# Padding in pieces of two experts, TensorE on warm-up products until the last stage, output bias on the residual rows

## The chip, the cores and the metric

One NeuronCore of a Trainium2 chip runs the whole program. The metric is the device time of one execution in microseconds (us). Engines are named as in the profile: PE (TensorE), DVE (VectorE), ACT (ScalarE), POOL (GpSimd), SP (SyncE, which issues most transfers).

## The reference

One transformer block over 4096 tokens of width 256: causal attention on the normalised input with a residual, then a mixture of 8 experts (top 2) on the normalised result with a second residual.

```python
x = L0_attn_x                                   # (1, 4096, 256), float32
x = x + attn(_layernorm(x), Qw, Kw, Vw)         # causal, scale 1/16
# ffn on _layernorm(x):
h = xn @ W_in + b_in
probs = softmax(h @ W_gate + b_gate)            # 8 experts
route = the two largest probs of a token, made to sum to 1
eout_e = relu(h @ W1[e] + b1[e]) @ W2[e] + b2[e]   # hidden 1024
x = x + (sum_e route_e * eout_e) @ W_out + b_out
```

## The kernel before, in words

Every engine runs its own program in order; semaphores join them. A float32 product is made of three float32r products of high and low parts (`mm3`, lines 37 to 41), so DVE and ACT split every operand in two: ACT casts the high part, DVE subtracts to get the low one.

**Attention stage.** The order of all its work is one list, `plan` (`make_plan`, lines 54 to 147, and the insertions at 185 to 194), and each engine walks the list and does its part of each item. Query tiles are 128 rows (`NT` = 32), x is loaded and normalised in pairs of tiles (`ln1`, `xT`, `qm`, `v`), and for query tile i come scores (`qk`), the maximum (`mx`), exponentials (`ex`), transposes (`tp`), products with V (`pv`) and the division with the residual (`fin`, lines 1265 to 1276), whose result is stored to DRAM as `x_after_attention`. Beside that, for units u of two tiles (`ln2`, `fT`, `t`, `route`, `pre`, `place`), the stored rows are loaded again (`ld2`, lines 566 to 573), normalised, multiplied by W_in, routed, and scattered by POOL into `routed_rows` in DRAM, a region of 4352 rows for each expert (lines 680 to 691).

Since an expert's tiles of 256 rows are read whole, the regions are first filled with padding rows (`fill`, lines 502 to 508): fill u writes 256 rows in each of the 8 experts' regions, 2056 KB in one transfer, 17 fills in all, and one small pad tile. SP issues fills 0 and 1 and the pad tile ahead of the plan (lines 522 to 525) and fill k + 2 at item `("xT", k)`, behind the load of x pair k + 2 (lines 527 to 532). POOL waits for fill u before it scatters unit u (line 684), and DVE waits for the scatters of unit u - 1 at `("t", u, 0)` (line 1280). Semaphore `padded[u % 2]` counts fills.

SP's queue is in order: at `mx` it loads residual rows, at `fin` it waits for DVE and stores the result.

**Expert stage.** 39 tiles of 256 routed rows (`tile` on PE 1043 to 1063, on DVE 1386 to 1415, on ACT 817 to 830; `load` on SP 582 to 606; `store` on POOL 694 to 705). On PE a tile is four quarters of the first layer into `ps_h`, then 32 products of the second layer into two PSUM banks `ps_e[p][0]` and `ps_e[p][1]`, one for each half of 128 rows, interleaved by h. Then DVE evicts both halves (bias line 1410, low part line 1414), and POOL scatters both halves to `expert_rows` in token order (line 703). Near the end SP loads W_out, b_out and all rows of `x_after_attention` into `xall` (lines 613 to 619).

**Last stage.** SP waits for all scatters (line 629) and loads two experts' rows of each token for 16 pairs of token tiles (`yt`, 512 KB each, eight ahead). For each pair ACT weighs one expert's rows (line 852), DVE adds the other's (line 1435), PE transposes (line 1084), ACT and DVE split (lines 864, 1451), PE multiplies by W_out, with b_out as a product of two rows ahead of it (line 1096), and DVE adds the residual rows (line 1461) for the store. Between the expert stage and this one PE has 16 and 20 warm-up products on `ident` (`keep_warm`, lines 260 to 263, called at 1073 and 1075):

```python
            keep_warm(pe, ps_x, 16)
            keep_warm(pe, ps_c[0], 20)
            for h in range(NH + 1):
                if h < NH:
                    pe.wait_ge(moe_done, h + 1)
```

The bias rows need constants from POOL (lines 709 to 713), a cast on ACT (842 to 844) and a split on DVE (1442).

## Time and profile before

| | |
|---|---|
| median of 3 runs | 1096.66 us (1095.91 to 1100.21) |
| the profiled execution | 1100.15 us, of it 1098.3 us span |
| mean granted clock of TensorE in it | 0.98 |
| PE busy | 1056.5 us, 96% |
| DVE busy | 884.7 us, 81% |
| ACT busy | 546.9 us, 50% |
| POOL busy | 196.5 us, 18% |

The profile is of one execution. Times in it run from the start of the span. A row of the engines' work in order of time gives start, duration, engine, line, operation, output <- inputs, and in brackets how long the engine had been idle before and what ended that. The granted clock is a share of 2.4 GHz: 1.00 or 0.50 at any moment, and in between where a stretch holds some of each. A busy PE is one that has products in flight, at either clock.

### The profile page before, as it was taken

The page shows a single profiled execution, that of the slowest core. Times are in us where ns is not written, and L with a number is a line of the kernel's source. Part 1 is how long each engine was busy: PE and PEld are TensorE (multiplying, and loading weights), DVE is VectorE, ACT ScalarE, POOL GpSimd, SP SyncE. Part 2 cuts the span into 40 slices and gives each one's busy share as a digit, 9 for nine tenths or more (in the row PEclk, how much of TensorE's full clock was granted, in tenths as well). Part 3 has the DMA queues.
Part 4 walks back from the last instruction along what each step waited for, and adds up shares of the span by engine and source line. Part 5 has one row for each costly group of instructions (what it writes and reads, how often), then busy time and mean ns, then how long its engine had stood idle before and what let it go on. Part 6 is the DMA issues. An engine that isn't in the chain of part 4 may idle for free.

```text
span 1098.3 us, 20832 instructions
## 1 busy us (share of the span) xinstructions
PE 1056.5 (96%) x6867; PEld 952.3 (87%) x6867; DVE 884.7 (81%) x2346; ACT 546.9 (50%) x1214; POOL 196.5 (18%) x253
## 2 busy tenths in 40 slices
PE   6979999999999999999868999999999999999988
PEld 5868888888888888888767999999999999999967
DVE  4769887778777777776678899999999999999656
ACT  2334344444443444444443666665665665665443
POOL 1001110111110111111111222322322322322200
PEclk9789999999999999999999999999999999999979
DMA  9846433234133131010405676677677667677584
GB/s 311 277 150 201 151 110 114 86 130 134 45 112 107 39 125 40 26 43 30 135 25 195 214 245 236 214 243 241 215 239 242 213 227 254 209 233 252 168 297 164
DMA packets 130244, 183.72 MB, mean 167 GB/s; under 512 B 15039, under 2 KB 94724, under 8 KB 130182
## 3 DMA queue, kind: packets, MB, share of 16 engines
q1 hardware_dynamic: 123366, 166.12, 46.3%
q0 software_dynamic: 6816, 16.83, 4.4%
q8 instruction: 33, 0.54, 0.2%
q14 instruction: 29, 0.24, 0.1%
HBM read 121.62 MB, written 63.12 MB: 168 GB/s over the span
## 4 chain that ended last, share of the span: by engine, by line
PE 86%; DVE 5%; DMA 4%; issue 2%; ACT 1%; SPq 1%; POOL 0%; POOLq 0%; DVEq 0%; ACTq 0%
PE ps_e L1059 12%; PE ps_o L1034 10%; PE ps_e L1061 6%; PE ps_h L39 6%; PE ps_h L40 6%; PE ps_h L41 6%; PE ps_s L39 6%; PE ps_s L41 5%; PE ps_s L40 5%; PE ps_o L1036 5%; PE ps_t L1019 5%; PE ps_m L39 2%; PE ps_m L40 2%; PE ps_m L41 2%; DMA w1r<-in_L_ffn_W_dram 1%
## 5 line engine op out<-in xcount | busy, mean ns | idle before, releaser
L1059 PE MATMUL ps_e<-w,midTh 128*128 128x512 f32 x624 | 225.2, 400 | 4.1 <-DVE midTl L1392 4.1
L736 ACT ACTIVATE mid<-ps_h,b1s 128x256 f32<-128x256 f32 x312 | 131.8, 478 | 173.2 <-PE ps_h L41 169.2
L1061 PE MATMUL ps_e<-w,midTl 128*128 128x256 f32 x624 | 176.9, 283 | 0.0
L703 POOL DMA_INDIRECT expert_rows<-esb,eidx x78 | 103.0, 1321 | 348.8 <-DVE esb L1414 336.2
L1059 PEld LDWEIGHTS ps_e<-w,midTh 128*128 128x128 f32 x624 | 118.1, 189 | 29.9 <-DVE midTl L1392 4.4
L783 ACT ACTIVATE scores<-scores,negm 128x512 f32<-128x512 f32 (+2 forms) x144 | 98.8, 687 | 90.5 <-DVE negm L1256 90.5
L1061 PEld LDWEIGHTS ps_e<-w,midTl 128*128 128x128 f32 x624 | 118.2, 189 | 0.0
L1250 DVE CUSTOM_DVE_ANT_0 scores<-ps_s,causal 128x512 f32<-128x512 f32 (+2 forms) x144 | 92.9, 645 | 30.5 <-PE ps_s L41 20.4
L1392 DVE TENSOR_TENSOR midTl<-mid,midTh 128x512 fp32r<-128x512 f32 x156 | 108.1, 693 | 5.3
L1034 PE MATMUL ps_o<-V,PT0h 128*128 128x512 f32 x272 | 104.6, 417 | 7.2 <-DVE PT0l L1263 7.2
L688 POOL DMA_INDIRECT routed_rows<-trow,slot x64 | 63.7, 995 | 230.2 <-DVE slot L1343 215.9
L1034 PE MATMUL ps_o<-V,PT1h 128*128 128x512 f32 x256 | 97.3, 412 | 0.3 <-DVE PT1l L1263 0.2
L39 PE MATMUL ps_h<-xrTh,w11h 128*128 128x256 f32 x320 | 90.8, 284 | 0.0
L39 PE MATMUL ps_h<-xrTh,w10h 128*128 128x256 f32 x304 | 87.1, 286 | 3.6 <-ACT mid L736 3.5
L41 PE MATMUL ps_h<-xrTh,w11l 128*128 128x256 f32 x320 | 90.1, 282 | 0.0
L40 PE MATMUL ps_h<-xrTl,w11h 128*128 128x256 f32 x320 | 90.1, 282 | 0.0
L1390 DVE CAST midTh<-mid 128x512 fp32r<-128x512 f32 x156 | 66.2, 425 | 26.3 <-ACT mid L736 26.3
L40 PE MATMUL ps_h<-xrTl,w10h 128*128 128x256 f32 x304 | 86.2, 284 | 0.0
L41 PE MATMUL ps_h<-xrTh,w10l 128*128 128x256 f32 x304 | 86.1, 283 | 0.0
L792 ACT CAST PT0h<-ps_t 128x512 fp32r<-128x512 f32 (+2 forms) x72 | 40.4, 561 | 90.4 <-PE ps_t L1019 90.1
L1019 PE MATMUL ps_t<-ident,scores 128*128 128x128 f32 x528 | 81.8, 274 | 0.5 <-ACT scores L783 0.5
L792 ACT CAST PT1h<-ps_t 128x512 fp32r<-128x512 f32 (+3 forms) x72 | 38.7, 537 | 82.8 <-PE ps_t L1019 82.8
(224 smaller groups left out, 2825.3 us busy)
## 6 DMA issues: line engine op xcount, KB each, us to landing
scores<-in_L_ffn_W_dram SPq DMA_DIRECT2D x38, 1024.0 KB, 5.2
routed_rows<-pad SPq DMA_DIRECT2D x17, 2056.0 KB, 10.3
w1r<-in_L_ffn_W_dram SPq DMA_DIRECT2D x19, 1024.0 KB, 5.2
w2r<-in_L_ffn_W_dram SPq DMA_DIRECT2D x19, 1024.0 KB, 7.6
xr<-routed_rows SPq DMA_DIRECT2D x39, 257.0 KB, 2.7
yt<-expert_rows SPq DMA_DIRECT2D x16, 512.0 KB, 5.0
b2s<-in_L_ffn_b_dram SPq DMA_DIRECT2D x39, 128.0 KB
xn<-in_L_attn_x_dram SPq DMA_DIRECT2D x16, 256.0 KB, 3.4
```

Of the source, the lines that this page charges most:

```text
L39: pe.matmul(out, w[0], m[0], start=start, stop=False)
L40: pe.matmul(out, w[0], m[1], start=False, stop=False)
L41: return pe.matmul(out, w[1], m[0], start=False, stop=stop)
L703: pool.indirect_dma_start(yk, bass.IndirectOffsetOnAxis(ap=eidx[p][:, s:s + 1], axis=0), esb[p][:, s, :], None, bounds_check=K2 * S - 1, o ...
L736: r = nc.scalar.activation(mid[:, h, :], ps_h[q % 2][:, k * TS:(k + 1) * TS], ACT.Relu, bias=b1s[p][:, h:h + 1])
L783: nc.scalar.activation(p, p, ACT.Exp, bias=negm[:, i:i + 1], scale=SCALE, accum_out=lsum[:, i, c:c + 1]).then_inc(exp_done, 1)
L1019: last = pe.transpose(ps_t[g % 2][:, k * P:(k + 1) * P], scores[:, g % NS, k * P:(k + 1) * P], ident[:])
L1034: pe.matmul(ps_o[i % 2][:], ph, V[:, kt].rearrange("p k d -> p (k d)"), start=(kt == 0), stop=False)
L1059: pe.matmul(ps_e[p][s][:], mh, w2[wp][:, h].rearrange("q k d -> q (k d)"), start=(h == 0), stop=False)
L1061: last = pe.matmul(ps_e[p][s][:, 0:D], ml, w2[wp][:, h, 0, :], start=False, stop=(h == HC - 1))
L1250: dve.tensor_tensor_reduce(scores[:, g % NS, 0:w], ps_s[g % 2][:, 0:w], mask, 1.0, NEG, ALU.add, ALU.max, mxs[:, i, c:c + 1]).then_inc(sco ...
L1392: dve.tensor_tensor(midT[1][:, at, :], mid[:, at, :], f32(midT[0][:, at, :]), ALU.subtract).then_inc(mid_lo, 1)
```

## The change

1. `fill(n)` writes the padding of unit n // 4 for two experts only: 68 pieces of 514 KB, and the pad tile as a 69th. They are issued at the `mx` and `fin` items of the plan: none at the first 9 of these, one at each of the next 27, two at each of the rest until all are out. Nothing is issued ahead of the plan or at `xT`. `padded` counts pieces.
2. PE's last tile does the second layer for the first half of the rows, then for the second; DVE evicts and POOL scatters the halves one by one. The low part of W_out is made between them.
3. PE has 24 warm-up products instead of 20, then waits for the first `yt` load, then has 8 more.
4. b_out is loaded as 128 rows and DVE adds it to `xall` in four parts (`add_bias`), one ahead of the last tile's eviction, three behind it. The bias product and its constants go.

```diff
+    FE = 2
+    FP = E // FE
+    pieces, n = {}, 0
+    for k, it in enumerate([it for it in plan if it[0] in ("mx", "fin")]):
+        due = 0 if k < 9 else 1 if k < 36 else 2
+        pieces[it] = range(n, min(n + due, FP * (NH + 1) + 1))
+        n += len(pieces[it])
...
-            def fill(u):
-
-                if u >= 2:
-                    sp.wait_ge(padded[u % 2], 16 * (u // 2))
-                sp.dma_start(xs[0:E * REGION, :].rearrange("(e u p a) d -> u p e (a d)", e=E, a=2, p=P)[u],
-                             pad[:].rearrange("p a d -> p (a d)").unsqueeze(1).to_broadcast([P, E, 2 * ROW]))\
+            def fill(n):
+
+
+                u, e = n // FP, n % FP * FE
+                if n % FP == 0 and u >= 2:
+                    sp.wait_ge(padded[u % 2], 16 * FP * (u // 2))
+                sp.dma_start(xs[0:E * REGION, :].rearrange("(e u p a) d -> u p e (a d)", e=E, a=2, p=P)
+                             [u, :, e:e + FE, :],
+                             pad[:].rearrange("p a d -> p (a d)").unsqueeze(1).to_broadcast([P, FE, 2 * ROW]))\
                   .then_inc(padded[u % 2], 16)
...
-            fill(0)
-            fill(1)
-            sp.dma_start(xs[E * REGION:E * REGION + TS, :].rearrange("(p a) d -> p a d", p=P),
-                         pad[:]).then_inc(pad_tile, 16)
             for it in plan:
+                for n in pieces.get(it, ()):
+                    fill(n) if n < FP * (NH + 1) else fill_pad_tile()
                 if it[0] == "xT" and it[1] + 2 < NH:
 
                     sp.wait_ge(misc_full, job[it] + 1)
                     load_x(it[1] + 2)
-                if it[0] == "xT" and it[1] + 2 <= NH:
-                    fill(it[1] + 2)
...
-            sp.dma_start(bo_raw[:, 0, :], rows_bcast(b_out, 2)).then_inc(wo_in, 16)
-            sp.wait_ge(bo_zero, 1)
-            sp.dma_start(bo_raw[1:2, 1, :], rows_bcast(b_out, 1)).then_inc(wo_in, 16)
+            sp.dma_start(bo[:], rows_bcast(b_out, P)).then_inc(bo_in, 16)
...
-                    pool.wait_ge(padded[u % 2], 16 * (u // 2 + 1))
+                    pool.wait_ge(padded[u % 2], 16 * FP * (u // 2 + 1))
...
-                pool.wait_ge(e_out, t + 1)
                 for s in range(2):
+                    pool.wait_ge(e_out, t + 1 + (s if last else 0))
                     pool.indirect_dma_start(
...
-            pool.memset(bo_raw[:, 1, :], 0.0).then_inc(bo_zero, 1)
-            pool.iota(bo_sign_i[:], pattern=[[0, 1]], base=1, channel_multiplier=-2).then_inc(bo_const, 1)
-            pool.memset(ones_raw[:], 1.0)
-            pool.wait_ge(bo_const, 1)
-            pool.tensor_copy(bo_sign[:], bo_sign_i[:]).then_inc(bo_const, 1)
...
-            nc.scalar.copy(bo_hi[:], bo_raw[:, 0, :]).then_inc(wo_hi, 1)
-            act.wait_ge(bo_const, 2)
-            nc.scalar.copy(ones_row[:], ones_raw[:]).then_inc(wo_hi, 1)
...
+            def second(p, wp, q, halves):
+
+                for h in (2 * q, 2 * q + 1):
+                    for s in halves:
+                        mh, ml = (m[:, h, s * P:(s + 1) * P] for m in midT)
+                        pe.matmul(ps_e[p][s][:], mh, w2[wp][:, h].rearrange("q k d -> q (k d)"),
+                                  start=(h == 0), stop=False)
+                        last = pe.matmul(ps_e[p][s][:, 0:D], ml, w2[wp][:, h, 0, :], start=False,
+                                         stop=(h == HC - 1))
+                return last
+
...
+                    if last_tile:
+                        last = second(p, wp, q, (0,))
+                    else:
+                        last = second(p, wp, q, (0, 1))
                 last.then_inc(e_full, 1)
+                if last_tile:
+                    for q in range(HQ):
+                        last = second(p, wp, q, (1,))
+                    last.then_inc(e_full, 1)
...
-            keep_warm(pe, ps_c[0], 20)
+            keep_warm(pe, ps_c[0], 24)
+            pe.wait_ge(y_in[0], 16)
+            keep_warm(pe, ps_c[0], 8)
...
-                    pe.matmul(ps_y[k % NR][:], ones_row[:], bo[:].rearrange("k t d -> k (t d)"),
-                              start=True, stop=False)
...
+            def add_bias(g):
+
+                at = slice(g * XG, (g + 1) * XG)
+                dve.tensor_tensor(xall[:, at, :], xall[:, at, :],
+                                  bo[:].unsqueeze(1).to_broadcast([P, XG, D]), ALU.add).then_inc(xall_done, 1)
+
...
+                if last:
+                    dve.wait_ge(bo_in, 16)
+                    dve.wait_ge(xall_in, 16 * (NT // XG))
+                    add_bias(0)
                 if not head:
                     dve.wait_ge(e_stored[p], 32 * half(t))
-                dve.wait_ge(e_full, t + 1)
-                for s in range(2):
-                    r = dve.tensor_tensor(esb[p][:, s, :], ps_e[p][s][:, 0:D], b2s[p][:], ALU.add)
-                r.then_inc(e_half, 1)
-                dve.wait_ge(e_half, t + 1)
-                for s in range(2):
-                    r = dve.tensor_tensor(esb[p][:, s, :], ps_e[p][s][:, D:2 * D], esb[p][:, s, :], ALU.add)
-                r.then_inc(e_out, 1)
+                for part, halves in enumerate(((0,), (1,)) if last else ((0, 1),)):
+                    dve.wait_ge(e_full, t + 1 + part)
+                    for s in halves:
+                        r = dve.tensor_tensor(esb[p][:, s, :], ps_e[p][s][:, 0:D], b2s[p][:], ALU.add)
+                    r.then_inc(e_half, 1)
+                    dve.wait_ge(e_half, t + 1 + part)
+                    for s in halves:
+                        r = dve.tensor_tensor(esb[p][:, s, :], ps_e[p][s][:, D:2 * D], esb[p][:, s, :], ALU.add)
+                    r.then_inc(e_out, 1)
+                    if last and part == 0:
+                        dve.wait_ge(wo_hi, 1)
+                        dve.tensor_tensor(wo[1][:], wor[:], f32(wo[0][:]), ALU.subtract).then_inc(wo_lo, 1)
...
-            dve.wait_ge(wo_hi, 3)
-            dve.tensor_tensor(wo[1][:], wor[:], f32(wo[0][:]), ALU.subtract).then_inc(wo_lo, 1)
-            dve.scalar_tensor_tensor(bo[:], f32(bo_hi[:]).unsqueeze(1).to_broadcast([2, 2, D]), bo_sign[:, 0:1],
-                                     bo_raw[:, 1, :].unsqueeze(1).to_broadcast([2, 2, D]),
-                                     ALU.mult, ALU.add).then_inc(bo_done, 1)
+            for g in range(1, NT // XG):
+                add_bias(g)
             weigh(0)
...
                     if k == 0:
-                        dve.wait_ge(xall_in, 16 * (NT // XG))
+                        dve.wait_ge(xall_done, NT // XG)
```

## Rows read from the trace of the kernel before

**Rows 1.** The page, part 1: busy time, share of the span, instructions.
```profile
PE 1056.5 (96%) x6867; PEld 952.3 (87%) x6867; DVE 884.7 (81%) x2346; ACT 546.9 (50%) x1214; POOL 196.5 (18%) x253
```
**Rows 2.** Stretches of the start: length, busy (instructions) by engine, PEclk, DMA share, GB/s.
```profile
24.00:28.00 4.00, 0.00 (x0) 0.00 (x0) 2.80 (x13) 1.75 (x6) 0.00 (x0) 0.87 1.06 379
28.00:32.00 4.00, 3.73 (x15) 3.67 (x16) 3.35 (x13) 0.87 (x3) 0.00 (x0) 0.50 1.07 378
...
40.00:44.00 4.00, 3.83 (x25) 3.45 (x24) 2.23 (x7) 1.17 (x2) 0.00 (x0) 0.92 0.53 178
```
**Rows 3.** DVE's work in order of time, at the start.
```profile
18.23 0.69 DVE L1149 TENSOR_TENSOR xTl<-ps_m,xTh 128x512 fp32r<-128x512 f32 x1 [0.56 <-ACT xTh L754]
23.64 0.75 DVE L1129 BATCH_NORM_STATS2 stats<-xn 128x6 f32<-128x256 f32 x2 [4.72 <-DMA xn<-in_L_attn_x_dram]
...
41.66 0.69 DVE L1149 TENSOR_TENSOR QT0l<-ps_m,QT0h 128x512 fp32r<-128x512 f32 x1 [1.80 <-ACT QT0h L754]
...
60.00 0.75 DVE L1129 BATCH_NORM_STATS2 stats<-xn 128x6 f32<-128x256 f32 x2 [5.32 <-DMA xn<-x_after_attention]
...
69.15 0.69 DVE L1250 CUSTOM_DVE_ANT_0 scores<-ps_s,causal 128x512 f32<-128x512 f32 x1 [1.24 <-PE ps_s L41]
```
**Rows 4.** SP's issues in order of time, at the start.
```profile
6.79 1.20 SPq L506 DMA_DIRECT2D routed_rows<-pad  x2
...
12.76 1.20 SPq L499 DMA_DIRECT2D xn<-in_L_attn_x_dram  x1
...
47.83 0.49 SPq L506 DMA_DIRECT2D routed_rows<-pad  x1
48.95 0.36 SPq L572 DMA_DIRECT2D xn<-x_after_attention  x1
```
**Rows 5.** The page, part 6: issues, KB each, median us to landing.
```profile
routed_rows<-pad SPq DMA_DIRECT2D x17, 2056.0 KB, 10.3
...
xn<-in_L_attn_x_dram SPq DMA_DIRECT2D x16, 256.0 KB, 3.4
```
**Rows 6.** PE's work in order of time, between the last two stages.
```profile
1040.44 4.63 PE L263 MATMUL ps_c<-ident 128*128 128x128 f32 x40
...
1052.05 0.79 PE L1096 MATMUL ps_y<-bo,ones_row 2*128 2x512 f32 x1 [0.69 <-DVE midTl L1451]
```
**Rows 7.** Stretches of the end, columns as in rows 2.
```profile
1033.00:1034.00 1.00, 1.00 (x8) 0.87 (x7) 0.48 (x1) 0.29 (x2) 0.00 (x0) 1.00 0.07 17
...
1047.00:1048.00 1.00, 0.00 (x0) 0.00 (x0) 0.04 (x1) 0.91 (x2) 0.00 (x0) 0.78 1.06 404
...
1052.00:1061.00 9.00, 8.95 (x35) 7.42 (x35) 4.38 (x9) 2.90 (x7) 0.00 (x0) 0.50 0.86 305
```
**Rows 8.** DVE's work in order of time, at the end.
```profile
1037.14 0.76 DVE L1410 TENSOR_TENSOR esb<-ps_e,b2s 128x256 f32<-128x256 f32 x2 [3.66 <-PE ps_e L1061]
...
1065.66 0.69 DVE L1461 TENSOR_TENSOR res<-ps_y,xall 128x512 f32<-128x512 f32 x1 [0.40 <-PE ps_y L41]
...
1068.15 0.69 DVE L1461 TENSOR_TENSOR res<-ps_y,xall 128x512 f32<-128x512 f32 x1 [0.41 <-PE ps_y L41]
...
1094.97 0.69 DVE L1461 TENSOR_TENSOR res<-ps_y,xall 128x512 f32<-128x512 f32 x1 [1.33 <-PE ps_y L41]
```
**Rows 9.** The chain that ended last, in order of time: start, us, what.
```profile
1066.06 0.43 PE ps_y L1096
```
**Rows 10.** POOL's work in order of time, after the last tile.
```profile
1039.53 1.27 POOL L703 DMA_INDIRECT expert_rows<-esb,eidx  x1 [8.57 <-DVE esb L1414]
```
**Rows 11.** Line 703's instructions: ns min/median/max, first and last start, forms.
```profile
L703 POOL DMA_INDIRECT expert_rows<-esb,eidx x78: 978/1182/1946, 587.4 to 1041.1; - x78
```
**Rows 12.** DVE's groups by shape: busy us, mean ns, then idle before.
```profile
L1109 DVE TENSOR_TENSOR w11l<-w1r,w11h 128x1024 fp32r<-128x1024 f32 x38 | 46.3, 1218 | 0.6 <-ACT w11h L723 0.6
```
**Rows 13.** ACT's work in order of time, first steps of the last stage.
```profile
1047.02 0.91 ACT L852 ACTIVATE mid<-yt,route_w 128x256 f32<-128x256 f32 x2 [13.72 <-DMA yt<-expert_rows]
...
1049.89 0.91 ACT L852 ACTIVATE mid<-yt,route_w 128x256 f32<-128x256 f32 x2 [0.62 <-DMA yt<-expert_rows]
```

More of the change, by code:

```diff
@@ L205, in build_kernel @@
                 hijob[it] = len(hijob)
+    FE = 2
[5 more added lines that the diff above has]
+        n += len(pieces[it])
+    for u in range(NH + 1):
+        assert [it for it in plan[:plan.index(("place", u, 1))] if FP * u + FP - 1 in pieces.get(it, ())]
+    assert n == FP * (NH + 1) + 1
     def tiles_of(u):
@@ L577, in _ @@
                 sp.wait_ge(x2_stored[p], 16 * NH)
-            sp.wait_ge(padded[NH % 2], 16 * (NH // 2 + 1))
-            sp.wait_ge(padded[1 - NH % 2], 16 * (NH - NH // 2))
+            sp.wait_ge(padded[NH % 2], 16 * FP * (NH // 2 + 1))
+            sp.wait_ge(padded[1 - NH % 2], 16 * FP * (NH - NH // 2))
             sp.wait_ge(pad_tile, 16)
@@ L692, in _, with store @@
             pool.wait_ge(scattered, 16 * K2 * NT)
-            def store(t, p, head):
+            def store(t, p, head, last):
                 if not head:
@@ L708, in _ @@
             pool.wait_ge(pv_done, chunk0[NT])
-            pool.memset(bo_raw[:, 1, :], 0.0).then_inc(bo_zero, 1)
-            pool.iota(bo_sign_i[:], pattern=[[0, 1]], base=1, channel_multiplier=-2).then_inc(bo_const, 1)
-            pool.memset(ones_raw[:], 1.0)
-            pool.wait_ge(bo_const, 1)
-            pool.tensor_copy(bo_sign[:], bo_sign_i[:]).then_inc(bo_const, 1)
             for t in range(NTILES):
-                store(t, t % 2, t < 2)
+                store(t, t % 2, t < 2, t == NTILES - 1)
         @block.scalar
@@ L839, in _ @@
                 tile(t, t % 2, t < NTILES - 1, t == NTILES - 1)
-            act.wait_ge(wo_in, 48)
+            act.wait_ge(wo_in, 16)
             nc.scalar.copy(wo[0][:], wor[:]).then_inc(wo_hi, 1)
-            nc.scalar.copy(bo_hi[:], bo_raw[:, 0, :]).then_inc(wo_hi, 1)
-            act.wait_ge(bo_const, 2)
-            nc.scalar.copy(ones_row[:], ones_raw[:]).then_inc(wo_hi, 1)
             def weigh(h):
@@ L1055, in tile @@
                             pe.wait_ge(e_out, t - 1)
-                    for h in (2 * q, 2 * q + 1):
-                        for s in range(2):
-                            mh, ml = (m[:, h, s * P:(s + 1) * P] for m in midT)
-                            pe.matmul(ps_e[p][s][:], mh, w2[wp][:, h].rearrange("q k d -> q (k d)"),
-                                      start=(h == 0), stop=False)
-                            last = pe.matmul(ps_e[p][s][:, 0:D], ml, w2[wp][:, h, 0, :], start=False,
-                                             stop=(h == HC - 1))
+                    if last_tile:
+                        last = second(p, wp, q, (0,))
+                    else:
+                        last = second(p, wp, q, (0, 1))
                 last.then_inc(e_full, 1)
+                if last_tile:
+                    for q in range(HQ):
+                        last = second(p, wp, q, (1,))
+                    last.then_inc(e_full, 1)
             tile(0, 0, True, True, False)
@@ L1101, in _ @@
                                        [m[:, c, t, :] for m in moeT[k % NR]],
-                                       [w[:, c, :] for w in wo], False, t == 1 and c == DC - 1)
+                                       [w[:, c, :] for w in wo], c == 0, c == DC - 1)
                     last.then_inc(y_full, 1)
@@ L1405, in tile @@
                     make_tables()
+                if last:
+                    dve.wait_ge(bo_in, 16)
+                    dve.wait_ge(xall_in, 16 * (NT // XG))
+                    add_bias(0)
                 if not head:
                     dve.wait_ge(e_stored[p], 32 * half(t))
-                dve.wait_ge(e_full, t + 1)
-                for s in range(2):
-                    r = dve.tensor_tensor(esb[p][:, s, :], ps_e[p][s][:, 0:D], b2s[p][:], ALU.add)
-                r.then_inc(e_half, 1)
-                dve.wait_ge(e_half, t + 1)
-                for s in range(2):
-                    r = dve.tensor_tensor(esb[p][:, s, :], ps_e[p][s][:, D:2 * D], esb[p][:, s, :], ALU.add)
-                r.then_inc(e_out, 1)
+                for part, halves in enumerate(((0,), (1,)) if last else ((0, 1),)):
[10 more added lines that the diff above has]
+                        dve.tensor_tensor(wo[1][:], wor[:], f32(wo[0][:]), ALU.subtract).then_inc(wo_lo, 1)
             for p in range(2):
```

18 lines of the change are left out of this document (6 added, 12 removed).

## The prediction

> **What bounds the kernel now.** I read the engines' shares first, then the busy time and granted clock stretch by stretch, then the idle time of PE and DVE in the disturbed stretches, then the transfers behind it. PE is busy 96% of the span [rows 1], so a change can gain only where PE stands still or runs at the lower of its two clocks. There are two such places that this change touches.
>
> The first is the start. From 24 to 28 us PE does nothing, and the granted clock falls from 1.00 to 0.50 (2.4 to 1.2 GHz) near 27 us; it returns near 40.6 us (0.92 in the stretch 40 to 44) [rows 2]. DVE shows why: after its work at 18.23 us it is idle 4.72 us until an x tile lands at 23.64, and 5.32 us until the first x2 tile lands at 60.00 [rows 3]. SP shows what was ahead: the x load was issued at 12.76, behind two whole fills of 2056 KB at 6.79; the x2 load at 48.95 follows the fill of 47.83 [rows 4]. A fill takes 10.3 us to land, an x load 3.4 us in the median [rows 5], but these two took 10.9 and 11.0 (difference of the starts above). So loads on DVE's chain wait behind padding that nobody needs before POOL's first scatter, many steps later in the plan.
>
> The second is the end. The last warm-up product ends at 1045.07 (1040.44 + 4.63), the first output product starts at 1052.05 [rows 6]. The clock falls at about 1047.8 (0.78 in 1047 to 1048) and stays at 0.50 from 1052 to 1061 [rows 7]. At full clock a pair of token tiles takes 2.49 us, of which DVE is idle 0.41 (res at 1065.66 and 1068.15) [rows 8], and the bias product stands on the chain with 0.43 us [rows 9].
>
> **The change part by part.**
>
> *Padding.* The 17 fills and the pad tile become 69 pieces. By the plan's order the first is issued at fin(3) and the last at fin(27): none before either starved load, then one, later two per step. The bytes are the same; they go to stretches where loads have slack. SP issues 51 more transfers; at 0.60 us (half of the 1.20 for the two at 6.79 [rows 4]) that is 31 us of a queue that mostly waits, spread over most of the attention stage. If that cover were gone, SP's loads would start later by one or two issues, 1.2 us.
>
> First stall: without the fills the x load of 12.76 needs about its median 3.4 us and has landed before 18.9, so all of DVE's 4.72 goes. PE then idles some 1.5 us where it stood still for over 4, and I expect no fall of the clock: both falls on show came after PE had stood still for 2.7 us or more [rows 2, 6, 7]. The stretch from 28.3 to 40.6 then runs at 2.4 GHz: 12.3 us of PE work would shrink by up to 6.2. DVE has to follow, and its own work doesn't shrink, so I let two thirds, 4.2, reach the step at 41.66 [rows 3], which comes 8.9 earlier: 4.7 of wait and 4.2 of clock. Second stall: 5.3 of wait, and the 1.24 us wait at 69.15 on a PE that was slow again [rows 3]; I take 6.1. What is late next: the ACT-DVE chain of the early tiles, with DVE above 90% busy. Head: **-15.0 us**. Bounds: 6 if another chain binds after one stall, 17.5 if all of the clock's loss returns.
>
> *Last tile in halves.* PE does the same 32 products in another order, its end stays near 1037.1. Before, the eviction of both halves follows it (two adds of 0.76 us per pair from 1037.14 [rows 8]), then POOL's two scatters, the first 1.27 us from 1039.53 [rows 10], the second 0.98 at least [rows 11]. After, only one half's eviction (-0.75) and one scatter (-1.3) stand behind PE's end: up to -2.05. A wait is added: DVE waits for b_out and for all of xall before the first half. The four xall loads are the last of the tile stage, and the DMA share is down to 0.07 from 1033 to 1034 [rows 7], so they have landed near 1033.5, about when DVE finishes its last split. Queued behind this wait are add_bias(0), both halves' evictions and the low split of W_out, and POOL and SP wait for them. add_bias(0) has 2048 elements per partition; an add of 1024 in SBUF takes 1.22 us [rows 12], so I estimate 2.3 us: it ends near 1036, the first half and the split near 1037.5, just in time for the second half. I take **-1.5 us** for the first yt load, bounds -2.05 and +1 (xall late by 2.5). The other three add_bias (6.9 us) end near 1045.3, ahead of the first weigh, whose input arrives at 1047.02 [rows 13] less 1.5. This cover is thin: DVE has about 1 us to spare.
>
> POOL's scatter issues in this stage took 0.98 to 1.95 us, median 1.18 [rows 11]; the last ran while DVE was idle, and will now run beside add_bias, so I have put 0.2 us on it, inside the 1.5. The Trainium skill, GPSIMD Engine Reference, "8. Key points", says that GpSimd shares its SBUF interfaces with VectorE, with contention when a VectorE instruction has two SBUF inputs, as add_bias has. By that rule the issue would go towards the row's 1.95, and the sum would be 0.6 us worse.
>
> *Warm-up.* 40 products instead of 36 at 0.23 (4.63 by 20 [rows 6]) reach to 1046.0; yt lands near 1045.5, so the wait passes at once, and 8 more carry PE to 1047.8. The first output product depends not on them but on the third yt tile (ACT at 1049.89 [rows 13]) less 1.5, so it starts at 1050.5. PE's idle before it is about 1.7 us, so I expect the clock to hold.
>
> *Bias on DVE.* The 16 bias products go (0.43 each on the chain [rows 9]); PE's pair would take 2.06 us. DVE's pair is 2.49 less 0.41 = 2.08 [rows 8], so DVE becomes the bound by a hair: 2.1 us. Fourteen such pairs and two short last ones (1.6 each, no transposes) make 32.6 us; from 1052.05 to the last res at 1094.97 [rows 6, 8] it was 42.9. **-10.3 us**, half from the clock, half from the bias. Bounds: -5 (clock falls again) and -11.5 (DVE's pair at 2.0). Removing POOL's constants and ACT's two small copies gains nothing: POOL made them while it waited for its first tile, ACT after its last relu under PE's second layer; without these covers they would have cost 1 to 2 us once.
>
> Sum: -15.0 - 1.5 - 10.3 = **-26.8 us**. The profiled execution took 1100.15 us (span 1098.3 and 1.85 around it): 1073.3. It is 3.5 above the median of the runs, 1096.66, from which the sum gives 1069.9; no row tells where the 3.5 lie. I take 1071.5.
>
> **The rivals.**
>
> *The clock falls again in the last stage.* For it: between 1047.8 and 1050.5 PE has only eight transposes, and before, it fell after 2.7 us of idle [rows 6, 7]. Then about two and a half pairs run at 1.2 GHz, 3.6 instead of 2.1 each: +3.8, 1075.3 us. Against it: eight transposes are work, and the idle pieces between them are shorter than the one before either fall. No row here has transposes alone, so I can't test it further. Chance 0.13.
>
> *The start doesn't shrink,* because another chain binds at once (ACT's order, xres) and the clock falls all the same: 1086.5 us. Against it: both of DVE's long waits there name these loads [rows 3]. Chance 0.08.
>
> *The transfers set the last stage's pace.* Each pair moves 512 KB in and 256 KB out; at 2.1 us that is 375 GB/s, and 1052 to 1061 moved 305 [rows 7]. All 12.6 MB at 305 GB/s would take 41 us and end near 1085, as the forecast's last store does; at 250 GB/s it would be +8, 1079.5. Against it: loads run eight tiles ahead. Chance 0.05.
>
> *Padding comes late: slower.* POOL's scatter of a unit waits for that unit's four pieces, and DVE's next ("t", u, 0) waits for the scatter. Were SP held so long that each unit's last piece landed behind its place, each of 17 units would stall by about one piece, 10.3 / 4 = 2.6 us [rows 5]: +44, 1115 us; above 1.6 us per unit it eats the gain. Against it: the last piece is 34 plan steps or more ahead of its place everywhere. Chance 0.03.
>
> *The change doesn't act,* since the loads were slow for another reason and the warm-up ends too early: 1096 us, 0.03.
>
> **How the numbers follow.** The forecast has 0.68. A measurement of this kernel tells about 0.5%, 5.5 us, from no change. Faster: forecast and first three rivals, 0.94, less 0.01 for the two gains failing together: 0.93. Within 0.5%: 0.04. Slower: 0.03. The range goes from 1096.66 - 31 (17.5, 2.05, 11.5) = 1065.6 to the second rival, 1086.5; I set 1065 to 1085.
>
> **What would show it.** Right: no DVE wait on x or x2 loads over 1 us between 10 and 70 us; granted clock 1.00 from 24 to 44; the step at 41.66 near 32.7; clock 1.00 from the last tile to the end; first output product 1.5 us nearer to the last tile's end; pairs of 2.1 us with DVE without gaps; no stall on scatters or padding. Wrong: PE idle over 3 us in the first 60 us, a clock of 0.50 in the last stage, pairs above 2.3 us, DVE waiting for xall before the last tile's eviction, or waits of POOL on padding.

## The result, and the profile after

The changed kernel takes 1070.88 us (median of 4 runs, 1068.71 to 1072.37), the kernel before 1096.76 beside it: a ratio of 0.9762, 95% interval 0.9731 to 0.9792, or 25.9 us less. The forecast was 1071.5. The profiled execution after took 1072.37 us with a span of 1070.5; against the profiled execution before the span is 27.8 us shorter.

The page's first part, as [rows 1]:

```profile
PE 1040.9 (97%) x6875; PEld 941.9 (88%) x6875; DVE 890.7 (83%) x2349; ACT 546.1 (51%) x1212; POOL 195.1 (18%) x249
```

**The start.** Stretches of the changed kernel's start, as in [rows 2], then DVE's work in order of time, as in [rows 3]:

```profile
24.00:28.00 4.00, 3.96 (x29) 3.52 (x29) 3.37 (x11) 1.24 (x4) 0.00 (x0) 1.00 0.15 31
28.00:32.00 4.00, 4.00 (x31) 3.74 (x30) 3.72 (x17) 1.66 (x6) 0.00 (x0) 1.00 0.10 36
40.00:44.00 4.00, 3.94 (x33) 3.70 (x31) 3.67 (x13) 2.87 (x9) 0.00 (x0) 1.00 0.63 186
```
```profile
19.25 0.74 DVE L1137 BATCH_NORM_STATS2 stats<-xn 128x6 f32<-128x256 f32 x2
...
32.43 0.68 DVE L1157 TENSOR_TENSOR QT0l<-ps_m,QT0h 128x512 fp32r<-128x512 f32 x1
...
45.36 0.74 DVE L1137 BATCH_NORM_STATS2 stats<-xn 128x6 f32<-128x256 f32 x2
...
53.22 0.69 DVE L1258 CUSTOM_DVE_ANT_0 scores<-ps_s,causal 128x512 f32<-128x512 f32 x1
```

The two rows of statistics have no bracket: DVE no longer waits for x or x2. The DMA share where PE used to stand still is 0.15 instead of 1.06, and the granted clock stays at 1.00. The step that stood at 41.66 comes 9.2 us earlier, the one at 69.15 15.9 us earlier.

**The last tile and what follows it.** DVE, POOL and PE in order of time, around the end of the last tile (PE's first warm-up product starts at 1020.00 there, 1036.87 before):

```profile
1017.50 2.29 DVE L1397 TENSOR_TENSOR xall<-xall,bo 128x2048 f32<-128x2048 f32 x1 [1.20 <-DMA xall<-x_after_attention]
...
1021.55 0.42 DVE L1433 TENSOR_TENSOR esb<-ps_e,esb 128x256 f32<-128x256 f32 x1
1021.89 6.68 DVE L1397 TENSOR_TENSOR xall<-xall,bo 128x2048 f32<-128x2048 f32 x3
```
```profile
1021.42 0.97 POOL L708 DMA_INDIRECT expert_rows<-esb,eidx  x1 [7.51 <-DVE esb L1433]
1022.75 2.28 POOL L708 DMA_INDIRECT expert_rows<-esb,eidx  x1 [0.35 <-issue]
```
```profile
1020.00 3.74 PE L274 MATMUL ps_x<-ident 128*128 128x128 f32 x32
...
1030.01 2.05 PE L274 MATMUL ps_c<-ident 128*128 128x128 f32 x16 [0.92 <-DMA yt<-expert_rows]
...
1034.89 0.54 PE L39 MATMUL ps_y<-woh,midTh 128*128 128x256 f32 x1 [1.01 <-DVE midTl L1470]
```

The first output product stands 14.89 us behind the end of the last tile (15.18 before). Two things keep it there, which 5 and 6 take away one by one: DVE waits 1.20 us for the residual rows before the tile's first half, and the second scatter takes 2.28 us, where the second one before took 0.98. PE's wait for `yt` does not pass at once, but takes 0.92 us. The chain that ended last names the first of the two, and then the scatters:

```profile
1005.14 12.27 DMA xall<-x_after_attention
1017.56 2.15 issue
1020.71 0.71 issue
1021.42 0.61 POOL expert_rows L708
1022.75 3.41 DMA expert_rows<-esb,eidx
```

**The last stage.** Stretches as in [rows 7], then the evictions as in [rows 8]:

```profile
1034.00:1036.00 2.00, 1.11 (x5) 1.11 (x6) 1.86 (x4) 2.00 (x6) 0.00 (x0) 0.74 1.05 389
1036.00:1038.00 2.00, 2.00 (x12) 2.00 (x11) 0.41 (x2) 0.35 (x1) 0.00 (x0) 0.50 1.06 387
1038.00:1040.00 2.00, 2.00 (x18) 2.00 (x18) 1.94 (x5) 1.39 (x3) 0.00 (x0) 0.90 1.03 372
1040.00:1050.00 10.00, 10.00 (x84) 9.48 (x82) 10.00 (x21) 6.96 (x15) 0.00 (x0) 1.00 1.03 368
```
```profile
1045.95 0.68 DVE L1480 TENSOR_TENSOR res<-ps_y,xall 128x512 f32<-128x512 f32 x1
1047.94 0.68 DVE L1480 TENSOR_TENSOR res<-ps_y,xall 128x512 f32<-128x512 f32 x1
...
1067.22 0.69 DVE L1480 TENSOR_TENSOR res<-ps_y,xall 128x512 f32<-128x512 f32 x1 [0.84 <-PE ps_y L41]
```

The clock did fall, from about 1035.0 to 1038.4, 3.4 us. In the kernel before it was down from about 1047.6 (0.78 in 1047 to 1048 [rows 7]) to 1061.2, 13.7 us:

```profile
1061.00:1062.00 1.00, 1.00 (x5) 0.73 (x6) 1.00 (x3) 0.98 (x3) 0.00 (x0) 0.89 0.20 70
```

From 1040 to 1050 DVE is busy all of the 10 us: a pair takes 1.99 us and DVE sets it. From the first output product to the last eviction it is 32.33 us (42.92 before). The sum of the two profiled executions closes: 15.9 from the start, 1.0 in the stages between, 0.3 between last tile and first product, 10.6 in the last stage, 27.8 together.

### The profile page after: what moved, and what is told of

The parts are those of the page before. It is cut to its first block, busy times and chain, and to the rows that moved or that the text cites. A ratio compares the mean times of both kernels' runs of the same rounds, so it can differ in the third digit from the quotient of the medians.

```text
span 1070.5 us, 20895 instructions
## 1 busy us (share of the span) xinstructions
PE 1040.9 (97%) x6875; PEld 941.9 (88%) x6875; DVE 890.7 (83%) x2349; ACT 546.1 (51%) x1212; POOL 195.1 (18%) x249
## 4 chain that ended last, share of the span: by engine, by line
PE 86%; DVE 6%; DMA 3%; issue 2%; ACT 1%; SPq 1%; POOL 0%; DVEq 0%; POOLq 0%; ACTq 0%
PE ps_e L1046 12%; PE ps_o L1031 11%; PE ps_h L39 6%; PE ps_e L1048 6%; PE ps_h L41 6%; PE ps_h L40 6%; PE ps_s L39 6%; PE ps_s L41 6%; PE ps_s L40 6%; PE ps_o L1033 5%; PE ps_t L1016 5%; PE ps_m L39 2%; PE ps_m L40 2%; PE ps_m L41 2%; PE ps_x L891 2%
## 5 line engine op out<-in xcount | busy, mean ns | idle before, releaser
L1258 DVE CUSTOM_DVE_ANT_0 scores<-ps_s,causal 128x512 f32<-128x512 f32 (+2 forms) x144 | 92.8, 645 | 26.8 <-PE ps_s L41 16.9
```

Source lines behind the costliest of these rows:

```text
L1258: dve.tensor_tensor_reduce(scores[:, g % NS, 0:w], ps_s[g % 2][:, 0:w], mask, 1.0, NEG, ALU.add, ALU.max, mxs[:, i, c:c + 1]).then_inc(sco ...
```

## The experiments

Experiments 1 to 4, 5 to 8 and 9 to 12 each ran on one chip with the kernel before beside them (its medians 1093.49, 1094.68 and 1095.84). The times scatter by 2 to 5 us from one execution of a changed kernel to the next, by up to 8 for the kernel before, and the end of the last tile alone moves by 3 us. So effects of 1 to 3 us are read from three lengths in the trace, of one execution each. They count from the end of the last tile (the start of the first warm-up product) to SP's first `yt` issue, to the first output product, and from there to the start of the last eviction:

| kernel | yt issue | first product | to last eviction | median us |
|---|---|---|---|---|
| before | 6.35 | 15.18 | 42.92 | 1096.76 |
| after | 6.17 | 14.89 | 32.33 | 1070.88 |
| 1 padding alone | 6.33 | 15.19 | 42.87 | 1080.64 |
| 2 end alone | 6.34 | 15.34 | 30.96 | 1083.86 |
| 3 warm-up as before | 7.96 | 16.80 | 32.94 | 1071.11 |
| 4 bias product | 3.97 | 12.77 | 38.79 | 1074.59 |
| 5 additions held | 5.28 | 14.08 | 30.92 | 1067.88 |
| 6 own semaphore | 5.28 | 14.38 | 30.96 | 1068.79 |
| 7 last tile whole | 8.81 | 18.87 | 30.97 | 1072.41 |
| 8 three edits | 3.99 | 12.88 | 34.12 | 1069.71 |
| 9 changed kernel again | 6.76 | 15.73 | 30.92 | 1069.47 |
| 10 held, own semaphore | 3.98 | 12.79 | 30.91 | 1068.23 |
| 11 more warm-up | 6.12 | 15.92 | 30.98 | 1070.46 |
| 12 whole fills, late | 6.08 | 14.92 | 32.39 | 1071.00 |

**1. The padding alone.** The kernel before with `pieces`, the new `fill` and its waits; the rest as before.

> The kernel before with one part of the change: the padding in pieces of two experts, first at the tenth item; the end of the kernel is that of before. Theory (the start alone gives what the trace of after shows there): the first eviction of the start at about 32.4 us (41.66 before), the one behind the second stall at about 53.2 (69.15), and from there the order of before, so the execution is about 16 us shorter than the kernel before, 1081 us (1079.5 to 1082.5), and the last eviction of the last stage stands 42.9 us behind its first product as before. Rival (part of the gain that I put down to the end belongs to the padding, or the pieces cost something that the other parts hide): over 1 us away from 1081, up to 1085 or down to 1077.

Measured: 1080.64 us (1078.92 to 1084.22), ratio 0.9871 (0.9830 to 0.9911). DVE's two steps, in order of time:

```profile
32.28 0.68 DVE L1163 TENSOR_TENSOR QT0l<-ps_m,QT0h 128x512 fp32r<-128x512 f32 x1
...
53.05 0.69 DVE L1264 CUSTOM_DVE_ANT_0 scores<-ps_s,causal 128x512 f32<-128x512 f32 x1
```

The last tile ends 15.9 us earlier than before (1021.01 against 1036.87), and the lengths behind it are those of before. The theory holds: in the trace the start's gain is the padding's alone. By the medians of this chip it is less, 12.9 us, and the interval of the ratio allows 10 to 19. The kernel before scatters most: its seven runs here go from 1091.54 us at a mean granted clock of 0.987 to 1099.87 at 0.978, and its profiled execution, 1100.15 at 0.98, stands at the long end.

**2. The end alone.** The changed kernel with `fill` as before.

> The changed kernel with the padding written as before (whole fills of all experts at the start), so that only the end is changed. Theory (the two parts add up): the start as before (eviction behind the second stall at 69.15 us), the last stage's first product to last eviction about 32.3 us instead of 42.9, first product 14.9 us behind the last tile; about 11 us shorter than the kernel before, 1085.7 us (1084.5 to 1087). Rival (the parts overlap, the end gains only with the earlier padding, as the scatters or the loads of the end stand behind it): under 9 us, over 1087.5.

Measured: 1083.86 us (1081.38 to 1084.42), ratio 0.9900 (0.9858 to 0.9941), 9.6 us under the kernel before on this chip, 1.8 under my 1085.7 and 0.6 below the range that I gave. The end gains with the early padding too, 11.8 us by the lengths of the table. The difference of the medians is below that; the kernel before has the lowest of its medians here, 3.3 us under the one of the result. The start of this execution shows what the clock is worth there. DVE in order of time, then PE's busy time, clock, DMA share and GB/s by stretch:

```profile
23.83 0.75 DVE L1123 BATCH_NORM_STATS2 stats<-xn 128x6 f32<-128x256 f32 x2 [5.06 <-DMA xn<-in_L_attn_x_dram]
...
38.37 0.68 DVE L1143 TENSOR_TENSOR QT0l<-ps_m,QT0h 128x512 fp32r<-128x512 f32 x1
```
```profile
28.00:32.00 4.00, 3.55 (x15) 0.52 1.06 380
32.00:36.00 4.00, 4.00 (x31) 1.00 1.06 334
```

The wait for x is as long as in [rows 3] (5.06 against 4.72), but the clock is back at 1.00 by 32 us, not near 40.6 as in [rows 2], and the step comes at 38.37 instead of 41.66. So 3.3 us of what the first stall costs in the profile of before go with the late return of the clock and not with the wait.

**3. Warm-up products as before.**

```diff
-            keep_warm(pe, ps_c[0], 24)
-            pe.wait_ge(y_in[0], 16)
-            keep_warm(pe, ps_c[0], 8)
+            keep_warm(pe, ps_c[0], 20)
```

> The changed kernel with TensorE's warm-up products ahead of the last stage as before: 20 of them, no wait for the first gathered rows, no 8 more behind it. Theory (the products behind the wait are what keeps the time at the lower clock short): the granted clock is 0.50 for longer than the 2.7 us of after, as in the kernel before where it was down from about 1047 to 1061 us; as VectorE sets the pace of the pairs, part of it is hidden, and the time is 3 to 8 us over after's, 1074 to 1079. Rival (VectorE's pace hides it all): within 1 us of after's 1070.9. Second rival (the wait and the 8 products only delay the first transposes): up to 1 us faster, 1070.

Measured: 1071.11 us (1069.52 to 1071.97). PE stands 5.46 us ahead of the first transposes, which run at half clock, and the clock is down from about 1028.4 to 1038.6 us. PE's first transposes in order of time, then two stretches with the columns of [rows 2]:

```profile
1030.74 1.12 PE L1094 MATMUL ps_c<-ident,moe 128*128 128x128 f32 x4 [5.46 <-DVE moe L1455]
```
```profile
1034.00:1036.00 2.00, 2.00 (x10) 2.00 (x11) 1.22 (x3) 1.35 (x3) 0.00 (x0) 0.50 1.05 392
1036.00:1038.00 2.00, 2.00 (x11) 2.00 (x11) 1.15 (x3) 0.30 (x1) 0.00 (x0) 0.50 1.08 390
```

My theory of 3 to 8 us falls, and the median is the first rival's, within 1 us of after's. By the ratios, 0.9784 here and 0.9762 for after, 2.4 us lie between them, but the intervals overlap. The clock is down longer, as I said (the 2.7 us of my expectation for after are 3.4), but the last stage is only 0.6 us longer than in after and 2.0 longer than where the clock held (32.94 against 30.92 in 9): VectorE sets the pace of the pairs and hides the rest. The later first product is not the warm-up's: from the `yt` issue to it are 8.84 us here and 8.72 in after. What is later is the issue, as DVE waited 2.99 us for `xall` in this execution.

**4. The bias as a product again.** In the changed kernel, `add_bias` and its waits go; the bias product, its rows and POOL's constants come back.

> The changed kernel with the output bias as before: a product per pair of tiles on TensorE and its constants, no addition to the residual rows on VectorE and no wait for these rows ahead of the last tile. Theory (the bias product sets the pair, and the addition is what slows the second scatter): the pairs go at TensorE's pace, 2.4 to 2.5 us instead of 1.99, so 14 to 16 pairs cost about 7 us; POOL's second scatter issue takes about 1.0 us instead of 2.28 and the first product comes 1.5 to 2 us earlier; together about 5 us over after's, 1075 to 1077. Rival (the pair is set by VectorE and the bias product lies beside it): pairs of 2.0 us and a time 1 to 2 us under after's, 1069. Second rival (the scatter is slow for another reason): second scatter still about 2.3 us.

Measured: 1074.59 us (1073.63 to 1075.51). POOL's scatters, then two evictions:

```profile
1017.77 0.98 POOL L717 DMA_INDIRECT expert_rows<-esb,eidx  x1 [5.37 <-DVE esb L1444]
1020.45 0.98 POOL L717 DMA_INDIRECT expert_rows<-esb,eidx  x1 [1.70 <-DVE esb L1444]
```
```profile
1043.40 0.69 DVE L1493 TENSOR_TENSOR res<-ps_y,xall 128x512 f32<-128x512 f32 x1 [0.40 <-PE ps_y L41]
1045.87 0.69 DVE L1493 TENSOR_TENSOR res<-ps_y,xall 128x512 f32<-128x512 f32 x1 [0.39 <-PE ps_y L41]
```

Both halves of the theory hold. The pairs are at 2.47 us with DVE waiting for PE, and the last stage is 7.9 us longer than with the addition and the same full clock (38.79 against 30.92). Without the additions both scatters take 0.98 us, and `yt` is issued 2.2 us nearer to the last tile. The time came out 0.4 below the range I gave.

**5. Three additions held until POOL's second scatter is issued.** POOL writes a small tile behind its last scatter:

```diff
+            pool.memset(poke[:], 0.0).then_inc(pool_free, 1)
...
+            dve.wait_ge(pool_free, 1)
             for g in range(1, NT // XG):
                 add_bias(g)
```

> The changed kernel in which VectorE's last three additions of the bias wait until POOL has issued its second scatter (a small POOL write behind it and a semaphore). Theory (the additions beside it are what makes the scatter 2.28 us): it takes about 1.0 us, SyncE issues the first gathered rows 1.3 us earlier behind the last tile, and as the three additions (6.68 us) now start about 2 us later and end about when the rows are there, the first product comes 0 to 1.0 us earlier; time within 1 us of after's, 1070 to 1071. Rival (the scatter is slow for another reason, as its rows or its indices): 2.3 us as before, and the held additions end 3 us later, behind the rows: about 1.5 us slower, 1072.5.

Measured: 1067.88 us (1067.16 to 1069.51), ratio 0.9757 (0.9733 to 0.9782). The second scatter:

```profile
1020.17 0.97 POOL L710 DMA_INDIRECT expert_rows<-esb,eidx  x1 [0.35 <-issue]
```

0.97 us: the additions made it slow, the rival falls. The time is 2 us below the range I gave. In this execution the clock held, which is 1.4 us of the last stage (30.92 against 32.33); by the ratio, 0.9762 for after, no gain in time is proven.

**6. A semaphore of its own for the first group of residual rows.**

```diff
-                    "(t p) d -> p t d", p=P)).then_inc(xall_in, 16)
+                    "(t p) d -> p t d", p=P)).then_inc(xall0_in if g == 0 else xall_in, 16)
...
-                    dve.wait_ge(xall_in, 16 * (NT // XG))
+                    dve.wait_ge(xall0_in, 16)
```

> The changed kernel in which the first addition of the bias waits for its own group of residual rows alone (a semaphore of its own) and the other three for theirs. Theory (the wait for all four groups holds the halves of the last tile back): no wait ahead of the first addition, or under 0.3 us, where after had 1.20 and the kernel with the warm-up of before 2.99; the first scatter is issued about 1 us earlier against the last tile's end and the first product comes about 0.9 us earlier; the second scatter stays at about 2.3 us; 1070. Rival (the halves wait for TensorE anyway): no earlier scatter, no change, 1071.

Measured: 1068.79 us (1068.04 to 1070.37), ratio 0.9763 (0.9738 to 0.9788). The first addition and the second scatter:

```profile
1014.52 2.28 DVE L1398 TENSOR_TENSOR xall<-xall,bo 128x2048 f32<-128x2048 f32 x1
...
1019.30 2.28 DVE L1398 TENSOR_TENSOR xall<-xall,bo 128x2048 f32<-128x2048 f32 x1
```
```profile
1020.16 2.27 POOL L709 DMA_INDIRECT expert_rows<-esb,eidx  x1 [0.74 <-DVE esb L1434]
```

The wait is gone, the issue of `yt` comes 0.9 us nearer to the last tile than in after, 1.5 nearer than in 9; the second scatter is as slow as it was. The wait and the slow scatter are two costs. The first product comes only 0.5 us earlier than in after, where I gave 0.9.

**7. The last tile whole.** The changed kernel with the last tile multiplied, evicted and scattered as all others; the additions stay.

> The changed kernel with the last tile evicted and scattered whole, as before the change, the additions where the change has them. Theory (the halves give what I forecast, 1.5 us, and contention eats it in the change): first scatter 2.4 to 2.7 us behind the last tile instead of 1.4, the rows issued 0.7 to 2 us later behind it (6.17 us in after), and the time 0.7 to 2 us over after's, about 1072. Rival (the halves are worth nothing): within 0.4 us of after's.

Measured: 1072.41 us (1070.65 to 1073.52). The issue of `yt` comes 2.6 us later behind the last tile than in after, 2.1 later than in 9: the halves are worth more than I forecast, if both scatters would else run beside the additions, as here. The first product is late for one more reason: PE stood still for 3.74 us ahead of the first `yt` rows, and the clock was at 0.50 from about 1029.2 to 1036.0, before the last stage's length begins to count. POOL's two scatters in order of time, then DVE's additions beside them:

```profile
1019.98 2.82 POOL L708 DMA_INDIRECT expert_rows<-esb,eidx  x1 [8.46 <-DVE esb L1426]
1023.11 1.89 POOL L708 DMA_INDIRECT expert_rows<-esb,eidx  x1 [0.30 <-issue]
```
```profile
1019.66 2.28 DVE L1390 TENSOR_TENSOR xall<-xall,bo 128x2048 f32<-128x2048 f32 x1
...
1021.87 4.48 DVE L1390 TENSOR_TENSOR xall<-xall,bo 128x2048 f32<-128x2048 f32 x2
```

These rows also show how the scatter is slowed. The first scatter is issued 0.32 us into an addition that ends at 1021.94, and ends at 1022.80. The second is issued 1.24 us into the next one, which ends at 1024.15, and ends at 1025.00. In after the scatter starts at 1022.75, 0.86 us into an addition of 2.28 us from 1021.89, and ends at 1025.03; in 6 it starts 0.86 us into one from 1019.30 and ends at 1022.43. The starts differ, but each scatter ends 0.85 or 0.86 us behind the end of the addition that ran when it was issued: it is held until that addition is done, then needs 0.85 us, a little less than the 0.97 it takes alone. A scatter that is issued first is not held: in after the one of 1021.42 ran beside the addition that started 0.47 us behind it, and took 0.97.

**8. Both repairs, and the fourth addition moved** behind the second transposed pair, where DVE waits 1.59 us in after.

```diff
-            for g in range(1, NT // XG):
+            dve.wait_ge(xall_in, 16 * (NT // XG - 1))
+            dve.wait_ge(pool_free, 1)
+            for g in range(1, NT // XG - 1):
                 add_bias(g)
...
+                if h == 1:
+                    add_bias(NT // XG - 1)
```

> The changed kernel with three edits: the first addition waits for its own rows alone, the second and third are held until POOL has issued its second scatter, the fourth stands on VectorE behind the second transposed pair, where after waits 1.59 us for TensorE. Theory (wait and contention are both real and add up): both scatters about 1.0 us, the first rows issued about 4.0 us behind the last tile as in the kernel with the bias product (6.17 in after), first product about 13 us behind it (14.9), 0.7 us of the fourth addition on VectorE's path; 1.0 to 1.5 us faster than after, 1069.5. Rival (VectorE is short of time ahead of the last stage whatever the order): no faster than after, or up to 1 us slower.

Measured: 1069.71 us (1068.97 to 1072.48). The first product came as forecast, at 12.88 us, but the last stage took 3.2 us longer than in 5 and 6. The moved addition, and two evictions behind it:

```profile
1031.64 2.28 DVE L1401 TENSOR_TENSOR xall<-xall,bo 128x2048 f32<-128x2048 f32 x1
1034.02 0.69 DVE L1488 TENSOR_TENSOR res<-ps_y,xall 128x512 f32<-128x512 f32 x1
...
1038.89 0.69 DVE L1488 TENSOR_TENSOR res<-ps_y,xall 128x512 f32<-128x512 f32 x1 [0.81 <-PE ps_y L41]
```

The gap of 1.59 us in after was made by the slow clock; with the clock at full, DVE has 0.34 us there (5). So the addition costs nearly all of its length, PE stands behind DVE, and the clock is at 0.50 from about 1036.5 to 1039.9. The price I gave it, 0.7 us, was read from a stretch that the other two edits change.

**9. The changed kernel again**, for the chip of this group.

> The changed kernel itself once more, beside the three others on one chip, as differences of 1 to 3 us between runs of different chips can't be read (the kernel before has medians from 1093.5 to 1096.8 us there). Both theories: 1068.5 to 1071; a second scatter of about 2.3 us and a wait of 1 to 3 us for the residual rows; whether the granted clock falls for some 3 us at the start of the last stage may differ from one execution to the next, as it held in three other kernels with a wait of TensorE about as long.

Measured: 1069.47 us (1068.00 to 1071.68), ratio 0.9769 (0.9746 to 0.9791). The scatter took 2.27 us, the wait for `xall` 1.77. And the clock held, though PE waited longer for `yt` than in after (1.69 us against 0.92):

```profile
1029.69 2.05 PE L274 MATMUL ps_c<-ident 128*128 128x128 f32 x16 [1.69 <-DMA yt<-expert_rows]
```

**10. Held additions and own semaphore**, edits 5 and 6 together.

> The changed kernel with both repairs: the first addition of the bias waits for its own rows alone, and the other three are held until POOL has issued its second scatter; all three stay ahead of the first weighted rows. Theory (the wait and the contention are separate costs): no wait ahead of the first addition, both scatters about 1.0 us, the rows issued about 4.0 us behind the last tile (6.2 in the changed kernel), VectorE's additions end about 9.8 us behind it and hold the first weighted rows back by about 0.8 us, first product about 13.4 us behind it (14.9); 1.5 us faster than the changed kernel on the same chip, and up to 3 us where the clock fell in that one and holds in this one. Rival (as the additions end later than the rows arrive, VectorE eats the gain): first product 14.1 us or more behind the last tile, as in the kernel that only holds the additions.

Measured: 1068.23 us (1065.87 to 1068.86), ratio 0.9748 (0.9726 to 0.9770). First product 12.79 us behind the last tile (13.4 in my theory), 2.9 us nearer than in 9 at the same full clock and the same last stage. The times are only 1.2 us apart and their intervals overlap; the last tile of the profiled execution ended 1.1 us later than that of 9. The trace shows the gain, the times don't prove it.

**11. More warm-up.**

```diff
-            keep_warm(pe, ps_c[0], 24)
+            keep_warm(pe, ps_c[0], 28)
...
+                    if h < 2:
+                        keep_warm(pe, ps_y[NR - 1], (3, 4)[h])
```

> The changed kernel with 28 warm-up products ahead of the wait for the gathered rows instead of 24, and 3 and 4 more behind the first two transposed pairs. Theory (what lets the clock fall at the start of the last stage is TensorE's pauses there): granted clock 1.00 throughout, and 31 us from the first product to the last eviction instead of 32.3; up to 1.4 us faster than the changed kernel on the same chip where its clock fell, the same where it didn't. Rival (the products stand in the way of the transposes): first product later by 0.5 to 1 us, no gain.

Measured: 1070.46 us (1070.40 to 1073.07). The clock is 1.00 throughout and the last stage 30.98 us, but the first product comes 9.80 us behind the issue of `yt` instead of 8.97 in 9, where the clock held as well. The rival holds: no gain, the products stand in the way. Whether they hold the clock in an execution where it would fall is not told.

**12. Whole fills, late.** `FE = 8` and `due = 0 if k < 9 else (k - 8) % 2` in the changed kernel.

> The changed kernel with the padding written as whole fills of all eight experts (four times a piece's bytes), none ahead of the tenth item and then one at every other item, so that only the late start of the change is left and not its pieces. Theory (what the start gains comes from starting late, the size of a piece is worth little): the first eviction of the start at about 32.4 us, the one behind the second stall at 53 to 55 us; within 1.5 us of the changed kernel on the same chip. Rival (the small pieces keep the other loads from queueing behind 2 MB): a stall of 3 to 6 us comes back behind one of the whole fills and the time is 3 us or more over the changed kernel's.

Measured: 1071.00 us (1070.04 to 1071.96), 1.5 us over 9, with a ratio (0.9782) whose interval holds that of 9 (0.9769). In the profiled execution the clock fell in the last stage, which is 1.5 us longer there (32.39 against 30.92). DVE's two steps stand as in the changed kernel, and no stall comes back:

```profile
31.93 0.68 DVE L1157 TENSOR_TENSOR QT0l<-ps_m,QT0h 128x512 fp32r<-128x512 f32 x1
...
52.70 0.69 DVE L1258 CUSTOM_DVE_ANT_0 scores<-ps_s,causal 128x512 f32<-128x512 f32 x1
```

What the padding gains is the late start. The pieces of two experts are worth nothing that can be measured.

## Why the prediction came out as it did

**Padding, -15.0.** Right in the trace: -15.9 by the steps, and the padding alone gives it (1). Of the first stall 9.2 us came back where 8.9 was forecast, and the rows divide it much as the forecast did, 4.7 of wait and 4.2 of clock: DVE's statistics of x start 4.4 us earlier (19.25 against 23.64), and from there to the step it is 13.2 us instead of 18.0. In 2, with the clock back by 32 us, that stretch took 14.5, so 3.5 of these 4.8 us go with the clock; the rest is not divided. The term was worked out from an execution of the kernel before in which the clock came back late, so the gain over its median may be smaller, 12.9 us by the medians of 1. That the 3.5 us by which the profiled execution was above the median lie there would fit, but is not shown.

**Last tile in halves, -1.5.** This is the term that was mis-sized: -0.3 at the first product in after, and +0.16 and +0.55 in 2 and 9, which have the same end: next to nothing. The mechanism is real. With nothing in its way the issue of `yt` comes 2.4 us nearer to the last tile (6.35 to 3.98 in 10), more than the -2.05 that I gave as its bound. Two of my covers failed. The residual rows were to have "landed near 1033.5, about when DVE finishes its last split"; DVE waited 1.20 us for them, 1.07 to 2.99 in the other executions with this wait. It waits for all four loads, though its first addition needs one (6: -0.9). And the scatter beside the addition got 0.2 us in my sum, where it took 1.3 more (5: 2.28 to 0.97). The 0.2 was the distance from 0.98 to the median of [rows 11], 1.18, and even their largest, 1.95, was too low for a scatter that meets an addition of 2.28 us. The Trainium skill, GPSIMD Engine Reference, "8. Key points", which I had weighed against these rows, pointed the right way: it names a contention with VectorE instructions of two SBUF inputs, and the additions that 5 takes away are of this kind. The Trainium skill, SBUF — State Buffer, "Who interferes with whom", states of VectorE's 2-port modes that whoever issues first has the shared ports for the whole instruction and the other is blocked, not throttled. For an addition of two SBUF operands the rows of 7 show the same, with every end 0.85 or 0.86 us behind the addition's.

**Warm-up: "the wait passes at once", "I expect the clock to hold".** Both missed in the profiled execution. PE waited 0.92 us, since `yt` was not earlier, and the clock fell for 3.4 us. The forecast rested on both falls in the profile of before having come after PE had stood still for 2.7 us or more. (The second came at 1047.6, 2.5 us behind PE's last product, as 0.78 in 1047 to 1048 is read.) In after it fell at about 1035.0, and none of PE's pauses from the first warm-up product on was longer than 1.01 us: that step failed. The first rival's event came, but not its price. It cost 1.4 us (32.33 against 30.92 in 9) and not the rival's 3.8, because DVE sets the pairs and the slow stretch was shorter. In 9 the clock held. The added products and the wait are worth 0.6 to 2.0 us of the last stage (3), and nothing that the times show.

**Bias on DVE, -10.3.** Close in sum, -10.6, and DVE is the bound as forecast, at 1.99 us a pair instead of 2.1. That the sum is so close is luck: with the clock at full the stage takes 30.92 us (9) where the sum had 32.6, 12.0 us less than before and beyond the bound of 11.5, and the clock's fall, which the term did not have, took 1.4 of that back. The split was off. It was to be "half from the clock, half from the bias"; from 42.92 the clock takes 4.1 (38.79 in 4, with the bias product and the clock at full) and the bias 7.9 more (30.92 in 9).

**The other rivals.** Once the first three pairs are loaded nothing waits for transfers in the last stage, at a DMA share of 1.03 and 368 GB/s; the loads run eight pairs ahead. Padding held nobody up. The profile names it behind one wait of POOL, but that wait is as long as the same one in the kernel before, where DVE ended it. First after, then before:

```profile
176.96 1.00 POOL L693 DMA_INDIRECT routed_rows<-trow,slot  x1 [14.54 <-DMA routed_rows<-pad]
```
```profile
193.20 1.00 POOL L688 DMA_INDIRECT routed_rows<-trow,slot  x1 [14.53 <-DVE slot L1343]
```

So the total came out close in part by luck. The traces differ by 27.8 us where the sum was 26.8: the 1.2 us that the halves missed are as many as the 0.9 and 0.3 that the start and the last stage gave beyond their terms, and 1.0 came from the stages between, which had no term. And 1071.5, 0.6 from the median, was a choice between the 1073.3 and 1069.9 that the sum gave.

## What to carry to other kernels

Filler traffic that nothing needs yet belongs behind the first loads of the critical chain; when it is issued counts, not how finely it is cut. Work moved onto an idle engine ahead of a stage is not free if it holds back another engine's instruction on the path: look up what will run at the same moment, and give each part of a load its own semaphore. A gap seen in a profile can be used only if it is still there after the other edits.

## What the runs showed of the hardware that was not expected

An indirect scatter issue of POOL, 0.98 us by itself, takes 1.89 to 2.82 us when it is issued while VectorE adds two SBUF operands of 128x2048, and ends 0.85 to 0.86 us behind that addition; issued 0.47 us ahead of one, it took 0.97. TensorE's granted clock held after a wait of 1.69 us in one execution of the changed kernel (9); in another it fell, about 5 us behind the end of a wait of 0.92 us. So the length of that wait alone does not decide; what does stays open. At the start, too, behind waits for x of 5.06 and 4.72 us, the clock was back at 32 us in one execution (2) and near 40.6 in another.
